# A graph layer on one core: gathered rows summed by two TensorE products, slots of 12 passes, and edge runs found at multiples of 4

### Which function is being tuned?

```python
msg = x[src] + edge_attr                       # 400000 x 64
agg = segment_sum(msg, dst, 12500)
h   = relu(agg @ W1 + b1)                      # 64 -> 128
out = layernorm(x + h @ W2 + b2)               # 128 -> 64, then over the 64
```

### Which lines change?

- The count part grows from 84 to 86 rows of five chunks: 430 chunks are counted and 195 gathered.
- Starts of passes are multiples of 4 edges (FINE) instead of 16, so a window has to leave room for 3 surplus edges instead of 15. The starts are searched in a slanted range, with another first element in each partition.
- Slots hold up to 12 node widths instead of 10, and the costs by which windows are chosen are other numbers.
- For the first third of the gathered chunks (64 of 195) VectorE adds nothing: TensorE multiplies the edge rows and the fetched rows, both into the same sum. The other mixes, and all marks, are made for two chunks in one instruction.
- Between two pieces of a slot (its parts in different units) TensorE does a share of `multiply`.
- Fetched rows have six buffers instead of five, edge rows of gathered chunks six instead of eight, and some loads and stores of whole lists are cut at a multiple of 16 rows.

```diff
-CROWS = 84
-FINE = 16
+CROWS = 86
+SLOT = 12
+FINE = 4
...
-            cost = sum(t * (195 + 92 * w) for t in ts) / nodes
+            cost = sum(t * (85 + 86 * w) for t in ts) / nodes
...
-        while (at + n < len(passes) and (at + n) % P and passes[at + n][2] == width and n < 10
-               and (n + 1) * width * hi <= 10 * hi):
+        while (at + n < len(passes) and (at + n) % P and passes[at + n][2] == width and n < SLOT
+               and (n + 1) * width <= SLOT):
...
-    cost = [x.n * (195 + 92 * x.width) + 500 for x in slots]
+    cost = [x.n * (67 + 51 * x.width) + 290 for x in slots]
...
-    FIRST, LAST = 90.0, 36.0 + 6.6 * gathered + 1.4 * groups
+    FIRST, LAST = 90.0, 36.0 + 6.45 * gathered + 1.4 * groups
...
+    BY_PE = GCH // 6 * 2
...
-    GSLOTS, XSLOTS, CSLOTS = 8, 5, 6
+    GSLOTS, XSLOTS, CSLOTS = 6, 6, 6
...
-            sp.dma_start(src_i, src_v).then_inc(src_in, 16)
-            sp.dma_start(dst_i, dst_v).then_inc(dst_in, 16)
+            for to, of, done in ((src_i, src_v, src_in), (dst_i, dst_v, dst_in)):
+                for a, b in in_sixteens(ROWS):
+                    sp.dma_start(to[a:b, :], of[a:b, :]).then_inc(done, 16)
...
                 if k >= XSLOTS and j == 0:
-                    pool.wait_ge(mixed, k - XSLOTS + 1)
+                    if k - XSLOTS < BY_PE:
+                        pool.wait_ge(summed, PLACE["gather", k - XSLOTS] + 1)
+                    else:
+                        pool.wait_ge(mixed, (k - XSLOTS - BY_PE) // 2 + 1)
...
-            def mix(k):
+            def mix(pair):
+                i, n = pair[0][2], len(pair)
...
-            def mark(place, kind, i):
+            def mark(pair):
+                (place, kind, i), n = pair[0], len(pair) * TILES
...
+                    pair = JOBS_AT[s][k:k + 2]
+                    mark(pair)
+                    if pair[0][1] == "gather" and pair[0][2] >= BY_PE:
+                        mix(pair)
...
-                for j in range(TILES):
+                steps = [[(of, j) for of in parts for j in range(TILES)] for parts in rows]
+                for n in range(max(len(x) for x in steps)):
                     for half, (place, kind, i) in enumerate(pair):
...
+                parts = len(SLOTS[s].pieces) if s < NS else 1
+                for k in range(parts):
+                    if s < NS:
+                        count_piece(s, k)
+                    for b, h0, h1 in MULTIPLY.get(s, []):
+                        if h0 + (h1 - h0) * k // parts < h0 + (h1 - h0) * (k + 1) // parts:
+                            multiply(b, h0 + (h1 - h0) * k // parts, h0 + (h1 - h0) * (k + 1) // parts)
```

More of the change, by code:

```diff
@@ L19 @@
 Piece = namedtuple("Piece", "unit at cols opens closes")
+Range = namedtuple("Range", "first step length")
 def rare_above(mean, cap):
@@ L86, in plan @@
     for g in range(groups):
[L87 to L90, removed]
+        starts = [before(b) for b, _, _ in windows[g * P:g * P + P]]
+        low = [math.floor((e - 5.5 * spread(e)) / FINE) - 1 for e in starts]
+        high = [math.ceil((e + 5.5 * spread(e)) / FINE) + 1 for e in starts]
+        best = None
+        for step in range(counted // FINE // P):
+            first = min(a - p * step for p, a in enumerate(low))
+            length = max(a - p * step for p, a in enumerate(high)) - first
+            if best is None or length < best.length:
+                best = Range(first, step, length)
+        ranges.append(best)
     return units, slots, windows, ranges
@@ L106, in narrow_chunks, with in_sixteens @@
     return count
+def in_sixteens(rows):
+    return (0, rows // 16 * 16), (rows // 16 * 16, rows)
 def within(value, top):
@@ L128, in timeline @@
         gathers_at[s].append(divmod(g, 5))
-    jobs = [(36.0 + chunk * (k + 1) + 5.0, "gather", k) for k in range(gathered)]
-    jobs += [(70.0 + (LAST - 70.0) * (i + .5) / counted, "count", i) for i in range(counted)]
-    jobs.sort()
+    pairs = [(36.0 + chunk * (k + 2) + 5.0, "gather", k) for k in range(0, gathered - 1, 2)]
+    pairs += [(70.0 + (LAST - 70.0) * (i + 1.) / counted, "count", i) for i in range(0, counted - 1, 2)]
+    pairs.sort()
     jobs_at = [[] for _ in range(S + 1)]
     s = 0
-    for place, (_, kind, i) in enumerate(jobs):
-        t = jobs[min(place | 1, len(jobs) - 1)][0]
+    for q, (t, kind, i) in enumerate(pairs):
         while s < S and begin[s] < t:
             s += 1
-        jobs_at[s].append((place, kind, i))
+        jobs_at[s] += [(2 * q, kind, i), (2 * q + 1, kind, i + 1)]
+    kind, i = ("gather", gathered - 1) if gathered % 2 else ("count", counted - 1)
+    jobs_at[S].append((2 * len(pairs), kind, i))
     return gathers_at, jobs_at
@@ L157, in build @@
     GCH = NCH - CCH
+    assert NCH % 2 == 1
     COUNTED = CCH * CHUNK
@@ L164, in build @@
     NARROW_ROWS = narrow_chunks(N, E, CHUNK, SLIM, CCH) // TILES
-    width_of = lambda kind, i: SLIM if kind == "count" and i < NARROW_ROWS * TILES else WIN
+    width_of = lambda kind, i: SLIM if kind == "count" and (i | 1) < NARROW_ROWS * TILES else WIN
     HI = -(-N // P)
@@ L182, in build @@
     assert UNITS[-1].first + UNITS[-1].nodes <= N and BLOCKS >= 4 and GROUPS <= P
-    SPAN = max(b - a for a, b in RANGES)
+    SPAN = max(x.length for x in RANGES)
+    in_rows = lambda n: -(-max(1, n) // 16) * 16
+    FRONT = in_rows(-min(x.first for x in RANGES))
+    BACK = in_rows(max(x.first + (P - 1) * x.step + x.length for x in RANGES) - CFINE)
     REC = 3 * FINE
     RUN = P // FINE
-    PAD = max(0, max(RANGES[r // P][1] + RUN * j + RUN for r, (_, _, j) in enumerate(WINDOWS)) - CFINE)
-    assert PAD <= 5 * P
+    nth = [j for _, _, j in WINDOWS] + [WINDOWS[-1][2]] * (GROUPS * P - len(WINDOWS))
+    PAD = max(RANGES[r // P].first + r % P * RANGES[r // P].step + RANGES[r // P].length + RUN * (j + 1) for r, j in enumerate(nth))
+    PAD = -(-(PAD - CFINE) // P)
+    assert 0 < PAD <= RUN and max(FRONT, BACK) <= 160 * P
     DENSE = [u for u, x in enumerate(UNITS) if max(x.passes) * P > TOP]
@@ L208, in build @@
     SEARCH = at_slots([(max(0, GROUP_FIRST[g] - 11), g) for g in later])
-    SUBTRACT = at_slots([(max(0, GROUP_FIRST[g] - 5), g) for g in later])
-    TURN_TABLE = at_slots([(max(0, GROUP_FIRST[g] - 6), g) for g in later])
+    SUBTRACT = at_slots([(max(0, GROUP_FIRST[g] - 6), g) for g in later])
+    TURN_TABLE = at_slots([(max(0, GROUP_FIRST[g] - 5), g) for g in later])
     MULTIPLY, TURN_SUMS, ADD_SUMS = {}, {}, {}
@@ L221, in build @@
         ADD_SUMS.setdefault(min(to + 3, NS), []).append(b)
+    BY_PE = GCH // 6 * 2
+    assert BY_PE % 2 == 0 and BY_PE <= GCH
     XC = PARTS * D + 1
     LAG = 2
-    OSLOTS = 4
+    OSLOTS = 2
     RING = 3
     TABLES = 3
-    GSLOTS, XSLOTS, CSLOTS = 8, 5, 6
+    GSLOTS, XSLOTS, CSLOTS = 6, 6, 6
     edge_v = edge_attr.rearrange("(c p j) f -> c p (j f)", p=P, j=TILES)
@@ L265, in build @@
         xmsg = sb("xmsg", [P, XSLOTS * TILES * D])
-        onehot = [sb(f"onehot{s}", [P, TILES * WIN]) for s in range(OSLOTS)]
-        oh_lo = [sb(f"oh_lo{k}", [P, 10 * P], bf16) for k in range(RING)]
-        oh_key = [sb(f"oh_key{k}", [P, 10 * HI], bf16) for k in range(RING)]
+        onehot = [sb(f"onehot{s}", [P, 2 * TILES * WIN]) for s in range(OSLOTS)]
+        oh_lo = [sb(f"oh_lo{k}", [P, SLOT * P], bf16) for k in range(RING)]
+        oh_key = [sb(f"oh_key{k}", [P, SLOT * HI], bf16) for k in range(RING)]
         tables = [sb(f"tables{k}", [P, 2 * P, 2], f16) for k in range(TABLES)]
@@ L279, in build @@
         run_t = sb("run_t", [P, GROUPS])
+        row_at = sb("row_at", [P, 1])
+        begins = [sb(f"begins{k}", [P, 1]) for k in range(2)]
         sums = sb("sums", [P, XC])
@@ L305, in build @@
         record_out = counts[0][0:CROWS, 0:FINES * REC].bitcast(f32).rearrange("t (b k) -> t b k", k=REC // 2)
-        pad_out = onehot[0][:, 0:5 * REC // 2]
+        pad_out = onehot[0][:, 0:PAD * REC // 2]
+        front_out, back_out = (oh_lo[1 + k][0:16, 0:n // 16].bitcast(i16) for k, n in enumerate((FRONT, BACK)))
         node_list, run_list = (counts[1][0:1, k * LIST:(k + 1) * LIST].bitcast(i16) for k in range(2))
@@ L309, in build @@
         list_i = [onehot[1][0:GROUPS, k * P // 2:(k + 1) * P // 2].bitcast(i16) for k in range(2)]
-        list_f = [onehot[2][0:GROUPS, k * P:(k + 1) * P] for k in range(2)]
+        list_f = [onehot[1][0:GROUPS, (k + 1) * P:(k + 2) * P] for k in range(2)]
         XH = HI // 2
@@ L439, in load_most @@
             def load_most(g):
-                a, b = RANGES[g]
+                x = RANGES[g]
                 if g >= 2:
                     sp.wait_ge(searched, g - 1)
-                sp.dma_start(most_b[g % 2][:, 0:b - a],
-                             most_dram[a:b].rearrange("(o n) -> o n", o=1).broadcast_to([P, b - a])).then_inc(most_in[g % 2], 16)
+                sp.dma_start(most_b[g % 2][:, 0:x.length],
```

(110 more changed lines are left out.)

28 lines of the change are left out of this document (18 added, 10 removed).

### Where does the old version spend its time?

The page is one execution under the profiler, slowest core; times in us unless marked ns, Lnnn a source line. Parts: engine busy times, 40 slices in busy tenths (PEclk is TensorE's granted clock), DMA queues, the critical chain, the costliest instruction groups (busy, mean ns, idle before and its releaser), DMA issues.

```text
span 1504.3 us, 43214 instructions
## 1 busy us (share of the span) xinstructions
PE 1220.1 (81%) x15541; PEld 986.0 (66%) x15542; DVE 1345.7 (89%) x3537; ACT 840.7 (56%) x1767; POOL 1074.1 (71%) x1139
## 2 busy tenths in 40 slices
PE   1235777788887887888888888899999999999996
PEld 1134655556666777786655555688888888888854
DVE  4659999999998899899999999999999999999644
ACT  1044445668445556566544444567777777766454
POOL 9758777777777777777777777777777777777312
PEclk8555569999998898899999999999999999999997
DMA  2833444444444444444444444444444444433134
GB/s 103 212 89 78 118 110 116 114 112 117 114 107 113 109 108 109 107 107 113 107 114 111 108 112 106 109 109 113 113 113 113 110 110 115 106 104 97 24 77 94
DMA packets 159272, 162.50 MB, mean 108 GB/s; under 512 B 53817, under 2 KB 141801, under 8 KB 158729
## 3 DMA queue, kind: packets, MB, share of 16 engines
q1 hardware_dynamic: 124679, 122.86, 28.0%
q0 software_dynamic: 34384, 36.90, 13.5%
HBM read 154.78 MB, written 4.85 MB: 106 GB/s over the span
## 4 chain that ended last, share of the span: by engine, by line
DVE 37%; PE 33%; issue 16%; DVEq 5%; ACT 1%; POOL 1%; DMA 0%; POOLq 0%; ACTq 0%
DVE oh_key L878 14%; PE sums_ps L1092 12%; PE counted_ps L1076 12%; DVE oh_lo L874 8%; DVE onehot L835 6%; PE chunk_ps L1059 5%; DVE lists L856 3%; DVE gmsg L828 3%; DVEq L848 3%; PE turn_ps L1104 2%; DVE less_b L788 2%; DVEq L856 1%; ACT counts L674 1%; POOL xmsg L572 1%; PE chunk_ps L1174 1%
## 5 line engine op out<-in xcount | busy, mean ns | idle before, releaser
L572 POOL DMA_INDIRECT xmsg<-in_x,idx_t x1025 | 993.3, 969 | 321.8 <-issue 308.3
L674 ACT CAST counts<-counted_ps 128x392 bf16<-128x392 f32 (+2 forms) x1375 | 675.2, 545 | 482.2 <-PE counted_ps L1076 468.8
L1076 PE MATMUL counted_ps<-oh_key,oh_lo 128*128 128x196 bf16 (+3 forms) x4206 | 526.5, 256 | 122.9 <-DVE oh_key L878 104.8
L878 DVE TENSOR_TENSOR oh_key<-counted_ps,tables 128x980 bf16<-128x980 f16 (+4 forms) x883 | 542.4, 614 | 0.0
L1092 PE MATMUL sums_ps<-x_parts,counts 128*128 128x193 bf16 (+4 forms) x4410 | 495.7, 249 | 0.1
L1076 PEld LDWEIGHTS counted_ps<-oh_key,oh_lo 128*128 128x128 bf16 x4206 | 291.9, 103 | 228.6 <-DVE oh_key L878 165.3
L1092 PEld LDWEIGHTS sums_ps<-x_parts,counts 128*128 128x128 bf16 (+4 forms) x4410 | 397.6, 109 | 37.7 <-issue 0.5
L874 DVE TENSOR_TENSOR oh_lo<-counted_ps,tables 128x640 bf16<-128x640 f16 (+3 forms) x883 | 413.0, 468 | 8.9
L1059 PE MATMUL chunk_ps<-onehot,cmsg 128*64 128x32 f32 (+1 forms) x4200 | 255.9, 232 | 25.5 <-DVE gmsg L828 23.0
L1059 PEld LDWEIGHTS chunk_ps<-onehot,cmsg 128*64 128x64 f32 x4200 | 221.8, 146 | 60.5 <-issue 43.1
L835 DVE TENSOR_TENSOR onehot<-counted_ps,rel_t 128x160 f32<-128x160 f32 (+1 forms) x625 | 234.1, 374 | 0.2
(11 more groups left out here) (96 smaller groups left out, 454.7 us busy)
## 6 DMA issues: line engine op xcount, KB each, us to landing
cmsg<-in_edge_attr SPq DMA_DIRECT2D x420, 160.0 KB
gmsg<-in_edge_attr SPq DMA_DIRECT2D x205, 160.0 KB
xmsg<-in_x,idx_t POOLq DMA_INDIRECT x1025
x_parts<-in_x SPq DMA_DIRECT2D x12, 256.0 KB, 3.4
out_nodes<-x_parts SPq DMA_DIRECT2D x12, 256.0 KB, 2.6
edge_records<-counts SPq DMA_DIRECT2D x1, 1575.0 KB
lists<-in_src SPq DMA_DIRECT2D x1, 1562.5 KB
lists<-in_dst SPq DMA_DIRECT2D x1, 1562.5 KB
```

Of the source, the lines that this page charges most:

```text
L572: pool.indirect_dma_start(xmsg[:, at * D:(at + 1) * D], None, x, bass.IndirectOffsetOnAxis(ap=idx_t[:, of:of + 1], axis=0)).then_inc(gathe ...
L674: nc.scalar.copy(to, ps.rearrange("p (n h) -> p h n", h=HI)).then_inc(unit_kept, 1)
L878: nc.vector.tensor_tensor(oh_key[s % RING][:, 0:n * w].rearrange("p (k n o) -> p k n o", k=n, o=2), key_ps[:, 0:w].rearrange("p (n o) -> p ...
L1076: mm = nc.tensor.matmul(unit_ps[u % BANKS][:, col:col + slot.key_cols], oh_lo[s % RING][:, n * P:(n + 1) * P], oh_key[s % RING][:, n * slo ...
```

### How fast was the old version?

| what | before |
|---|---|
| median of 3 runs | 1503.01 us (1501.53 to 1504.93) |
| profiled execution, its own time | 1506.2 us |
| its span | 1504.3 us |
| VectorE (DVE) busy | 1345.7 us, 89% |
| TensorE (PE) busy | 1220.1 us, 81% |
| GpSimd (POOL) busy | 1074.1 us, 71% |
| ScalarE (ACT) busy | 840.7 us, 56% |
| granted TensorE clock, 100 to 300 us | 0.72 |
| granted TensorE clock, 900 to 1200 us | 1.00 |

### What did the forecast say?

The prediction took GpSimd's gather chain as the bound once VectorE, nearly always busy, was relieved by over 220 us. It summed 1503 - 67 (ten chunks fewer) + 6 (start) = 1442 us, with a range of 1420 to 1480.

### Did it help?

New time over old: 1.0276, so slower.

The kernel became slower: 1544.34 us (1539.07 to 1551.0) against 1502.64 us, a ratio of 1.0276 with a 95% interval of 1.0255 to 1.0297. That is 42 us more, where 61 us less were forecast, and outside the range.

A forecast was written before the change was run, and what follows sets the result against it.

The forecast's parts named there:

- VectorE stops being the limit: Main stage: VectorE saves over 220 us of work, so it no longer sets the time.
- GpSimd's 67 us: Main stage: ten chunks fewer to gather at 6.68 us each take 67 us off GpSimd's chain.
- wait for nothing but its own issue: Main stage: GpSimd issues 1025 gathers from 39.7 to 1409 us, held up only by its own issue.
- Narrower waste in each window and larger slots take 140 us: VectorE's two one-hot groups (542.4 and about 413 us) shrink by some 15%, an estimate of 140 us.
- 44 and 45 us for pairs: VectorE: pairing saves 44 us of fixed cost in marks; mixing 131 chunks in 66 instructions saves 45 us.
- their sum, 221 us: VectorE: savings from paired marks, paired mixes and smaller one-hot groups together, put at over 220 us.
- TensorE's 77 us of new float32 products: Gathered third: 64 x 5 more products of 239 ns, 77 us, absorbed by TensorE's waits of over 100 us.
- The strongest way to the slower side that was named: Gathered third: TensorE becomes the limit, fetched-row buffers stay full, GpSimd stands still; 1513 us. Chance of slower overall 0.06.
- Give back 6 us at the start: Start: GpSimd waits for TensorE's first sums instead of VectorE's mix to reuse a buffer, costing 6 us.
- The chances named: Whole kernel: 0.91 for faster, 0.03 for within 0.2%, 0.06 for slower.

### Why was the prediction wrong?

The kernel took 1544 us, 42 more than the 1503 before, where 1442 had been forecast. The main cause of the slowdown, shown: VectorE adds the sums of a pair of chunks only one pair behind its mark, and after the change it waits there until TensorE has done that pair. With the adds moved one pair further back, and nothing else changed, the kernel took 1478 us, 66 less. The second cause: windows of three nodes. Without them the kernel took 1501 us, 44 less, which is shown; that they act through ScalarE's copies is read from the traces. With both undone it took 1442.0 us, and each of the two alone is as large as the whole slowdown.

- *"VectorE stops being the limit, and GpSimd's 67 us become the gain."* This is the step that failed. It holds only if each engine can run ahead of the others until its own work is done, and it took the freed time of one engine as time of the kernel. The two causes stood in between: gathers ended at 1427.5 us instead of the 1342 that 67 us less would give, and passes went on to 1452.4 us. GpSimd had been said to wait for nothing but its own issue, but it follows a static order in which record loads wait for VectorE's searches, 17.9 us before and 102.9 us after. With both causes undone that wait was 1.7 us and the gathers ended at 1338.4 us, 70.5 us earlier than before. So the term of 67 us was right as what GpSimd's chain can give, and wrong as what this kernel can collect.
- *What the ten chunks cost where they went was put at nothing.* They are 272 nodes more to count, and at the end of the kernel after it is the counting that is late, not GpSimd. Up to node 4983 the kernel after was 46 us ahead of the kernel before; from there to the last copy it took 200 us for 1005 nodes where the kernel before took 117 for 733. With the ten chunks gathered as before and all else changed, GpSimd waited only 2.8 us for searches, and the kernel took 1528 us: moving them had cost 16 us.
- *Why the short lag began to cost.* By the kernels' own timetable 313 pairs are spread over 883 slots before and 581 after; 5 pairs shared a slot with the pair before them, and 40 do now; 19 and 64 stood in the next slot. With two pairs in one slot VectorE can't build that slot before TensorE has run through all that it had, and TensorE then has nothing to count: in one such place VectorE waited 2.71 us, and TensorE 1.74 us right after it. In total VectorE's wait at the adds went from 20.9 to 122.4 us, and TensorE's for the keys from 104.8 to 170.8 us. In the kernel before, moving the adds back gave 4.4 us. That the coarser slots did it is read from the timetable and the timeline and is not shown: slots of 10 were not run with the rest of the change, nor was a lighter VectorE, or `multiply` between the pieces of a slot, tried apart from them.
- *"Narrower waste in each window and larger slots take 140 us", and 44 and 45 us for pairs.* The two one-hot groups went from 955 to 821 us, 134 less, the marks from 234 to 191 and the mixes from 98 to 53. Each term was right, and their sum, 221 us, was not what VectorE got: its busy time fell by 114 us. About 22 us are work that the change added and the prediction left out, longer searches above all (30.6 to 38.6 us, and 5.4 us for their new first elements). The other 85 us were never there: a duration contains an overlap with the next instruction. All of VectorE's durations together fell by 199 us, to 1370, and its busy time by 114, to 1232. With 1001 instructions fewer, some 0.08 us of each "fixed cost" saved was never a cost.
- *What finer starts do to ScalarE was left out.* With room for 3 surplus edges instead of 15, three nodes fit one pass from node 4983 on, and the window choice takes them, since its price of a pass has no term for ScalarE's copy. Each such unit needs a ScalarE copy of 294 elements that takes 0.51 us of its time for three nodes, where four nodes take 0.44. ScalarE was busy 174 of 200 us from 1240 us on. Without these windows it was 124 of 190 us, though there were 167 passes more. The prediction never asked what ScalarE does, as its share was 56% on average.
- *TensorE's 77 us of new float32 products, absorbed by its waits.* Not the cause of the slowdown: with these additions back on VectorE the kernel took 1544.1 us, the same as with them. That the waits absorbed them is not shown. TensorE's wait for the keys was not longer without the products (161.9 against 170.8 us), and its granted clock from 100 to 500 us was lower (0.76 against 0.86), so that its busy time there was 302 against 297 us. The size was too large as well: durations of products overlap, and those that read the fetched rows kept TensorE busy for 31.1 us in all, not 77. The strongest way to the slower side that was named, TensorE full in the gathered third, was therefore not what happened; that its time (1513) had the right sign is luck.
- *Give back 6 us at the start.* Small, and no larger than what it replaced: GpSimd waited 11.6 us for TensorE's sums, where it had waited 12.9 us for VectorE's mixes, and its first gather began at 43.2 instead of 39.7 us.
- *The forecast number was met by another kernel.* With both causes undone the time was 1442.0 us, the forecast to the microsecond. That is in part luck: the longer lag gives the kernel before 4.4 us too, so that against it the change gains 56 us and not 61, and what the ten chunks cost on the counting side was in no term.
- *The profile had the warning.* From 1000 to 1400 us TensorE and VectorE of the kernel before were each busy 387 of 400 us. With two engines that full and coupled by rings of two or three, work taken from one of them can't all become time of the kernel; how much of it does, the coupling decides. The chances named (0.91 for faster) took no account of it.

### What carries over to other kernels?

When a change frees one engine, list the other waits between the engines before booking the gain: each fixed lag or ring says how far one engine may run ahead, counted in units of work, and that room can be used up when steps are merged and two units fall into one. A wait that moves from one engine to its partner and back (here 122 and 171 us) can be a sign of too short a lag and not of too much work, and is tested by moving the waiting instruction alone. Work that is moved from one engine has a price on those that take it, which belongs in the sum. A cost model that picks shapes needs the price on every engine that handles them, in the stretch where they are used.

### What did the runs show of the hardware?

ScalarE's copy from PSUM into runs of n bf16 elements, 98 runs in one instruction, took 502 ns for runs of 4 (392 elements), 687 ns for runs of 3 (294 elements) and 708 ns for runs of 5 (490 elements), means of one in the kernel after; the kernel before had 507, 642 and 708 ns. It is not the length alone. When each copy in the trace of the kernel after is set beside its unit in the kernel's plan, the 722 runs of 4 that begin at a multiple of 4 elements took 497 ns, and the ten that do not 871 ns; 45 such copies in the kernel before took 847 ns. Runs of 3 took 616, 661, 758 and 718 ns where they began 0, 1, 2 and 3 elements behind a multiple of 4. Why the place matters was not tried.

VectorE instructions that follow each other without a wait start before the one ahead has ended by its own duration: in the timeline above a mark of 0.82 us was followed after 0.74 us, a one-hot of 0.96 us after 0.87 and one of 0.76 us after 0.68. So durations sum to more than the busy time, 1370 against 1232 us in the kernel after.

With the first third's additions on VectorE the granted clock from 100 to 500 us was 0.76 instead of 0.86, a mean between the levels of 1.2 and 2.4 GHz. The kernel before had 0.84 there, so the products alone don't explain it, and the time did not follow.
